# Row maxima turned by a DMA, inverse sums sooner, and a lead of 24 maxima in two parts, in a fused attention and feed-forward kernel

## The chip, the cores and the metric

The kernel runs on one core of one Trainium2 chip. The metric is the time of one execution on the device, in microseconds. Three runs of the kernel before gave 1391.77, 1393.59 and 1399.45 us; their median is 1393.59.

## What is computed

Eight sequences of 1024 rows and 256 columns pass through an attention layer and a feed-forward layer, each between two layer norms and added to its input:

```python
def reference(x, Wq, Wk, Wv, Wo, weight, alpha, bias):
    x = x + layernorm(attn(layernorm(x), Wq, Wk, Wv, Wo))
    w = ternary(weight) * alpha
    return x + layernorm(layernorm(x) @ w.T + bias)
# attn: 16 query heads of 16 columns, 4 key and value heads, rotary q and k,
#       softmax(q k' / sqrt(256)) v, then @ Wo
```

The softmax is whole: each of its 16 x 1024 rows per sequence has its maximum subtracted.

## The kernel before

**Stages.** All is written out by hand, one instruction stream for each engine, with semaphores between them. The work is cut into 16 **halves** (class `Half`): a sequence `b` and one half `qc` of its 512 query rows. A half has 32 **steps** `s`, four **groups** (one key head and its four query heads) of eight steps (`KT`), a step being 128 keys. `schedule` calls `half(h)` for each in order. Halves are counted from 0 here; the even ones have `qc` 0 and carry most of the next sequence's projections (`pro`), the odd ones carry its values (`pro1`). Ahead of half 0 lies the **lead** of 12 steps (s = -12 to -1) in which only maxima are made.

**A step.** TensorE makes the scores with keys on partitions, four matmuls of 128 x 512 (L1331) into a ring of three PSUM banks. ScalarE takes each out of the ring with an exponential (L1113). Two steps later (`LAG`) `values` multiplies the probabilities with `v_cols` (L1300), in two pieces of columns; where these stand in the step is told by `values_at`. The `pv` bank collects the eight steps of a group, and in step s % 8 = 2 ScalarE copies it to `heads` (`read_heads`, L1188); the next group's first values wait for that.

**Maxima.** A step also makes a twelfth-step-ahead share of the row maxima: two **units**, each two matmuls of 128 x 512 with queries on partitions (`maxima`, L1278) into one side of `smax`, and one reduction of 128 x 1024 by VectorE (`reduce_max`, L1719). A step's four places i are: unit 0's two matmuls at i = 0 and 1, unit 1's at i = 2 and 3. A unit's first matmul waits until the unit two before it is read, since both use one side. Score and maxima matmuls use different row halves of TensorE and run side by side.

**The way of the maxima to the scores.** When a group's 16 maxima are there, ScalarE writes their high part (`high_max`, L1132, step s % 8 = 4) and GpSimd the low part (`split_max`, L994 and L996). TensorE turns them (job "MT", L1454, at the end of step s % 8 = 5), ScalarE copies the result out of the ring to `max_rows` (L1086), and SyncE writes that into two rows of `q_rows` with two DMAs (L871). The scores of the next group wait for these at its first step (`max_loaded`), so that the subtraction is part of the matmul.

**The way of the sums.** SyncE moves `heads` out with two DMAs, `sums` and `pairs` (L813, L815, one semaphore), VectorE inverts the sums (L1726), SyncE stores the inverses and spreads them (L821, L828), GpSimd multiplies (`scale_heads`, L655 to L662). For a half's first pair of groups the steps are 22, 22 and 25, for the last pair 4, 4 and 7 of the next half. The output projection ("WO") follows in steps 8 to 12, the feed-forward one ("FF") in 25 to 28, GpSimd adds the bias behind it (L639), and norms run on VectorE and GpSimd between.

**The lead.** The 16 units of group 0 are halved for VectorE: `first_maxima` makes near - far in one bank and near in another, ScalarE takes the positive part of the one (L1123), and VectorE adds and reduces over 512 columns (L1716). The 8 units of group 1 are made as everywhere else.

Of the kernel before, what the change touches and what calls it, by code (L numbers as in the profile page):

```python
# [70 lines left out]
TURN = (-LEAD) % KT + 1  # L71
# [27 lines left out]
INVERT, SPREAD, SCALED = {22: 0, 4: -1}, {22: 0, 4: -1}, {25: 0, 7: -1}  # L99
# [43 lines left out]
class Half:  # L143


    def __init__(self, b, qc, scores=True, maxima=STEPS, turned=range(1, HKV + 1), pro=None, pro1=None,
# [27 lines left out]
        self.very_first = scores and not flush  # L174
        self.behind = 1 if scores and epi is not None else 0
# [23 lines left out]
    def jobs(self, s):  # L199
        out = [("MT", s // KT)] if self.turns(s) else []  # L200
# [12 lines left out]
    def values_at(self, s):  # L213

        kinds = [job[0] for job in self.jobs_behind(s, 1)]
        if kinds and kinds[0] not in ("XT", "VN"):
            return {3: ALL}
        return {1: (0, 1), 3: (1, 2)}

    def jobs_behind(self, s, i):  # L220

        if i == 1 and self.scores:
            return [job for job in self.jobs(s) if job[0] != "MT"]
        if i == 3:
            return [job for job in self.jobs(s) if job[0] == "MT" or not self.scores]
        return []
# [10 lines left out]
def sandwich_kernel(nc, x, wq, wk, wv, wo, wf, alpha, bias, rope_q, rope_k, out):  # L237
    ctx = ExitStack()
    with ctx:
# [12 lines left out]
        k_neg = sb("k_neg", [P, HALF], F16)  # L252
# [7 lines left out]
        max_parts = sb("max_parts", [P, 2, 2, MROWS, KVP * ST], F16)  # L260
        max_rows = sb("max_rows", [MROWS * G * ST, 2, P], F16)
# [96 lines left out]
        larger = probs[:, 3, 0, :]  # L358
# [31 lines left out]
        max_scaled = sem("max_scaled")  # L390
        max_loaded = sem("max_loaded")
        pv_step = sem("pv_step")
        heads_read = sem("heads_read")
        heads_moved = sem("heads_moved")
        inverted = sem("inverted")
# [251 lines left out]
        def scale_heads(eng, h, pair):  # L647

            eng.wait_ge(inv_spread, (h.pair0 + pair + 1) * 16)

# [27 lines left out]
        def between(eng, h, s):  # L678

            if s in SCALED and (h.scores if SCALED[s] >= 0 else h.flush):  # L680
                scale_heads(eng, h, SCALED[s])
# [32 lines left out]
        def _(eng):  # L714
# [91 lines left out]
            def move_heads(h, g):  # L806

                eng.wait_ge(heads_read, h.group0 + g + 1)
                at_least(eng, heads_moved, (h.group0 + g) * 32)
                if g % 2 == 0:  # L810
# [3 lines left out]
                   .then_inc(heads_moved, 16)  # L814
# [17 lines left out]
            def half(h):  # L832
# [9 lines left out]
                for s in h.steps:  # L842
# [31 lines left out]
                    if h.epi is not None and s == Y_TURN:  # L874
                        turn_act(h.epi[0] * 2 + h.epi[1])
                    if s in SPREAD and (h.scores if SPREAD[s] >= 0 else h.flush):
                        spread_inverses(h, SPREAD[s])
# [988 lines left out]
```

## Time and profile before

| | |
|---|---|
| median of the three runs | 1393.59 us |
| the profiled execution | 1392.4 us, of which the span of instructions is 1390.4 |
| instructions | 32411 |
| TensorE's granted clock, mean | 0.985 of 2.4 GHz |

The span runs from the first instruction of the program to the last; the 2.0 us around it are outside the profile. An engine's busy time counts its instructions of work, not its waits. TensorE's matmuls overlap, so that its busy time says little of how fast it is; the distance from one step's first matmul to the next step's is the better measure, and is what is used below.

### The profile page before, as it was taken

How to read it: one execution, taken by the hardware profiler on the slowest of the kernel's cores; microseconds unless marked ns; L12 is line 12 of the kernel's file. 1: busy time of each engine (PE TensorE's matmuls, PEld its weight loads, DVE VectorE, ACT ScalarE, POOL GpSimd, SP SyncE). 2: the span in 40 equal slices, each digit the busy share in tenths (PEclk: the TensorE clock that was granted, in tenths of full speed). 3: DMA queues.
4: the chain of work that ended last, by engine and by line, in shares of the span. 5: the costliest groups of instructions: out<-in, count | busy, mean ns of one | idle time of the engine just before them, and what ended most of it. 6: DMA issues, size and time to landing. Idle time of an engine off the chain costs nothing.

```text
span 1390.4 us, 32411 instructions
## 1 busy us (share of the span) xinstructions
PE 1354.2 (97%) x12632; PEld 400.1 (29%) x12632; DVE 1292.6 (93%) x1303; ACT 1219.3 (88%) x2430; POOL 778.9 (56%) x1048
## 2 busy tenths in 40 slices
PE   8899999999999999999999999999999999999997
PEld 6122222222222222222222222222222222222224
DVE  6899999999999999999999999999999999999845
ACT  3489999899999999999998999999999999999893
POOL 5633564757556575656637575465756546364243
PEclk9599999999999999999999999999999999999998
DMA  4222131612343131531316123441323313131111
GB/s 151 77 50 75 39 86 42 135 44 72 68 105 87 33 97 41 131 75 42 84 37 153 41 64 79 88 101 29 105 40 82 94 34 89 33 92 29 48 33 46
DMA packets 133324, 99.06 MB, mean 71 GB/s; under 512 B 78549, under 2 KB 119381, under 8 KB 131733
## 3 DMA queue, kind: packets, MB, share of 16 engines
q1 hardware_dynamic: 133028, 96.87, 28.1%
q8 instruction: 100, 1.64, 0.5%
q14 instruction: 52, 0.42, 0.1%
q10 hardware_dynamic: 144, 0.13, 0.0%
HBM read 46.01 MB, written 24.63 MB: 51 GB/s over the span
## 4 chain that ended last, share of the span: by engine, by line
PE 79%; DVE 7%; ACT 7%; POOL 2%; DMA 2%; issue 2%; SPq 1%; DVEq 0%; ACTq 0%; POOLq 0%
PE pv L1300 33%; PE smax L1278 31%; ACT probs L1113 5%; DVE row_max L1719 5%; PE ring L1537 3%; PE ring L1331 3%; PE ring L1501 3%; PE ring L1544 2%; ACT heads L1188 1%; PE ring L1483 1%; PE ring L1515 1%; DMA inv_rows<-inv_sums_dram 1%; ACT rot_in L1086 1%; DVE probs L1716 1%; DMA alpha_sb<-in_L_ffn_alpha 1%
## 5 line engine op out<-in xcount | busy, mean ns | idle before, releaser
L1719 DVE TENSOR_REDUCE row_max<-smax 128x1 f32<-128x1024 f32 x1008 | 1169.3, 1215 | 46.1 <-PE smax L1278 40.8
L1113 ACT ACTIVATE probs<-ring 128x512 f32<-128x512 f32 x2048 | 1100.7, 598 | 94.6 <-PE ring L1331 70.9
L1331 PE MATMUL ring<-q_rows,k_rows 50*128 50x512 f16 x2048 | 639.0, 384 | 1.9 <-DMA q_rows<-max_rows 1.8
L1300 PE MATMUL pv<-probs,v_cols 128*32 128x256 f32 (+1 forms) x7096 | 625.7, 424 | 6.1 <-ACT heads L1188 6.1
L1278 PE MATMUL smax<-k_rows,q_rows 48*128 48x512 f16 x2016 | 614.7, 385 | 7.6 <-DVE row_max L1719 4.1
L1278 PEld LDWEIGHTS smax<-k_rows,q_rows 48*128 48x128 f16 x2016 | 112.7, 94 | 458.7 <-DVE row_max L1719 245.1
L1300 PEld LDWEIGHTS pv<-probs,v_cols 128*32 128x32 f32 x7096 | 139.8, 108 | 345.7 <-issue 190.2
L1331 PEld LDWEIGHTS ring<-q_rows,k_rows 50*128 50x128 f16 x2048 | 131.7, 93 | 54.0 <-ACT probs L1113 47.6
L655 POOL TENSOR_TENSOR attnT<-pairs,inv_rows 128x512 f32<-128x512 f32 x31 | 39.5, 1275 | 186.8 <-DMA inv_rows<-inv_sums_dram 186.8
L994 POOL TENSOR_SCALAR row_unit<-row_max 128x16 f32<-128x16 f32 x64 | 16.7, 261 | 148.4 <-ACT max_parts L1132 148.0
L333 POOL TENSOR_SCALAR sf_nm<-sf_bn 128x4 f32<-128x4 f32 x15 | 3.4, 226 | 88.0 <-DVE sf_bn L1708 88.0
L1537 PE MATMUL ring<-wo_parts,attn_parts 128*128 128x256 f16 x360 | 50.3, 276 | 0.5 <-issue 0.4
L333 POOL TENSOR_SCALAR sy_nm<-sy_bn 128x4 f32<-128x4 f32 x15 | 3.5, 237 | 81.5 <-DVE sy_bn L1703 81.5
L639 POOL TENSOR_TENSOR act<-act,bias_sb 128x256 f32<-128x256 f32 x60 | 42.4, 728 | 1.1 <-ACT act L1177 1.1
L1086 ACT ACTIVATE rot_in<-ring 128x512 f32<-128x512 f32 (+1 forms) x43 | 24.4, 567 | 20.8 <-PE ring L1501 12.9
L1188 ACT ACTIVATE heads<-pv 128x512 f32<-128x512 f32 x64 | 38.5, 602 | 4.6 <-PE pv L1366 2.3
L626 POOL TENSOR_TENSOR res<-res,act 128x256 f32<-128x256 f32 x60 | 41.8, 728 | 0.0
L1501 PE MATMUL ring<-x_parts,wq_parts 128*128 128x512 f16 x168 | 41.1, 381 | 0.0
L1708 DVE BATCH_NORM_STATS2 sf_bn<-act 128x6 f32<-128x512 f32 x30 | 20.9, 697 | 21.6 <-POOL act L639 21.5
L1537 PEld LDWEIGHTS ring<-wo_parts,attn_parts 128*128 128x128 f16 x360 | 30.6, 98 | 29.5 <-issue 19.9
L662 POOL TENSOR_TENSOR attn_parts<-attnT,attn_parts 128x512 f16<-128x512 f32 x31 | 35.9, 1157 | 2.5
L645 POOL TENSOR_TENSOR res<-res,act 128x1024 f32<-128x1024 f32 x15 | 35.4, 2360 | 1.3
(226 smaller groups left out, 1040.7 us busy)
## 6 DMA issues: line engine op xcount, KB each, us to landing
q_stage_dram<-q_parts SPq DMA_DIRECT2D x48, 256.0 KB, 2.5
q_rows<-q_stage_dram SPq DMA_DIRECT2D x30, 384.0 KB, 5.6
res<-in_L_attn_x SPq DMA_DIRECT2D x16, 512.0 KB, 4.2
pairs<-heads SPq DMA_DIRECT2D x63, 128.0 KB
inv_rows<-inv_sums_dram SPq DMA_DIRECT2D x31, 256.0 KB
out<-res SPq DMA_DIRECT2D x15, 512.0 KB, 3.8
x_in<-in_L_attn_x SPq DMA_DIRECT2D x7, 1024.0 KB, 6.8
k_rows<-k_stage_dram SPq DMA_DIRECT2D x62, 96.0 KB, 2.9
```

The lines of the kernel that those rows point to most:

```text
L626: eng.tensor_tensor(res[:, t, :], res[:, t, :], act[:, t, :], ALU.add).then_inc(y_added, 1)
L639: eng.tensor_tensor(act[:, t, :], act[:, t, :], bias_sb[:, :], ALU.add).then_inc(biased, 1)
L655: eng.tensor_tensor(attnT[:, pair % DT, :], pairs[:, pair % DT, :], inv_rows[:, pair % DT, :], ALU.mult)\
L1086: eng.activation(dst, src, ACT.Copy, scale=unit).then_inc(ring_read, 1)
L1113: eng.activation(probs[:, s % PSLOTS, j, :], ring[:, (h.base + n) % RING, :], ACT.Exp, scale=score_unit).then_inc(ring_read, 1)
L1188: eng.activation(heads[:, g % 2, :], pv[:, :], ACT.Copy).then_inc(heads_read, 1)
L1278: mm = eng.matmul(smax[:, side, c, :], q_rows[at:to, qc, kv * KVP + jp, qt * P:(qt + 1) * P], k_rows[at:to, kv, c * 512:(c + 1) * 512], st ...
L1300: mm = eng.matmul(pv[j * VCOLS:(j + 1) * VCOLS, cols], v_cols[:, g, kt, :], probs[:, s % PSLOTS, j, cols], start=(kt == 0 and first == 0), ...
L1331: eng.matmul(ring[:, (h.base + n) % RING, :], k_rows[at:to, g, kt * P:(kt + 1) * P], q_rows[at:to, h.qc, g * KVP + j // 2, :], start=True, ...
L1501: mm = eng.matmul(dst[:, :], wq_parts[:, wm, dt, a[1], :], x_parts[:, xm, tiles, dt, :], start=(k + dt == 0), stop=(k == len(PRODUCTS) - 1 ...
L1537: mm = eng.matmul(dst[:, 0:D], at_part[:, a[0] * P:(a[0] + 1) * P], w, start=(k == 0), stop=(k == len(products) - 1))
L1719: eng.tensor_reduce(row_max[:, g % 2, at:at + 1], smax[:, side, :, :].rearrange("p c n -> p (c n)"), AX.X, ALU.max).then_inc(max_read, 1)
```

## The change

1. **Maxima turned by a DMA.** Job MT is gone from TensorE and ScalarE. SyncE turns both parts of the maxima with one transposing DMA from `max_cols` to `max_rows` (128 x 128, two bytes) at step s % 8 = 4, as soon as `split_max` is done, waits for it, and then issues the same two DMAs to `q_rows` as before. The spread of the last pair's inverses stands between the turn and that wait.
2. **Inverse sums sooner.** `sums` and `pairs` count on semaphores of their own. The last pair is inverted and stored at step 3 instead of 4.
3. **Heads scaled later.** The first pair's inverses are spread at step 25 instead of 22, and scaled at step 30 instead of 25, behind the bias sums; in the last half as before. `scale_heads` waits for `pairs` too.
4. **Values at i = 2.** In a group's first step of values (s % 8 = 2) with no projection in it, the first piece of the values stands behind i = 2 instead of i = 1.
5. **The lead.** All 24 units go the halved way, with a second row of `k_neg` made by ScalarE, and two scratch rows for VectorE instead of one.

The diff, cut to its core:

```diff
-TURN = (-LEAD) % KT + 1
+TURN = (-LEAD) % KT
...
-INVERT, SPREAD, SCALED = {22: 0, 4: -1}, {22: 0, 4: -1}, {25: 0, 7: -1}
+INVERT = {22: 0, 3: -1}
+SPREAD, SCALED = {25: 0, 4: -1}, {30: 0, 7: -1}
+SPREAD_LAST, SCALED_LAST = {22: 0, 4: -1}, {25: 0, 7: -1}
...
     def values_at(self, s):
...
-        return {1: (0, 1), 3: (1, 2)}
+        return {2 if s % KT == LAG and s < self.maxima else 1: (0, 1), 3: (1, 2)}
...
     def jobs(self, s):
-        out = [("MT", s // KT)] if self.turns(s) else []
+        out = []
...
+        max_cols = sb("max_cols", [P, 2, P], F16)
+        max_parts = max_cols[:, :, 0:MROWS * G * ST].rearrange("p a (r m n) -> p a r m n", r=2, m=MROWS)
+        max_rows = sb("max_rows", [P, 2, P], F16)
...
         def scale_heads(eng, h, pair):
             eng.wait_ge(inv_spread, (h.pair0 + pair + 1) * 16)
+            eng.wait_ge(heads_moved, (h.pair0 + pair + 1) * 2 * 16)
...
                     if h.turns(s):
+                        nth = h.group0 + s // KT + 1
+                        par = (s // KT + 1) % 2
+                        at_least(eng, max_loaded, (nth - 1) * 32)
+                        eng.wait_ge(max_split, (nth + 1) * 2)
+                        eng.dma_start_transpose(max_rows[:, par:par + 1, :], max_cols[:, par, :]).then_inc(max_turned, 16)
+                    if h.epi is not None and s == Y_TURN:
+                        turn_act(h.epi[0] * 2 + h.epi[1])
+                    if s in h.spread and (h.scores if h.spread[s] >= 0 else h.flush):
+                        spread_inverses(h, h.spread[s])
+                    if h.turns(s):
...
-                        eng.wait_ge(ring_read, h.done("MT", s // KT))
+                        eng.wait_ge(max_turned, (h.group0 + s // KT + 2) * 16)
...
-                    if h.lead and s + LEAD < KT:
+                    if h.lead:
                         take_above(s + LEAD)
+                        if s + LEAD == KT - 1:
+                            eng.wait_ge(k_loaded[1], 16 * 2)
+                            eng.activation(k_neg[0:SIDE + KROWS, 1, :], k_rows[0:SIDE + KROWS, 1, 0:HALF], ACT.Copy, scale=-1.0)\
+                               .then_inc(k_negated, 1)
...
                     for i, j in enumerate(h.order(s)):
-                        if h.lead and mg == 0:
+                        if h.very_first and s == 0 and i == 0:
+                            eng.wait_ge(lead_above, 2 * LEAD)
+                        if h.lead:
                             if i == 0:
-                                first_maxima(mkt)
+                                lead_maxima(mg, mkt)
...
             def reduce_max(h, g, unit):
                 eng.wait_ge(max_full, (h.group0 + g) * G * ST + unit + 1)
...
-                if h.lead and g == 0:
+                if h.lead:
...
             def invert(h, pair):
-                eng.wait_ge(heads_moved, (h.pair0 + pair + 1) * 2 * 32)
+                eng.wait_ge(sums_moved, (h.pair0 + pair + 1) * 2 * 16)
```

## Rows read from the trace of the kernel before

**Rows 1.** The page: busy time of each engine.
```profile
PE 1354.2 (97%) x12632; PEld 400.1 (29%) x12632; DVE 1292.6 (93%) x1303; ACT 1219.3 (88%) x2430; POOL 778.9 (56%) x1048
```

**Rows 2.** The page: the chain that ended last, by engine.
```profile
PE 79%; DVE 7%; ACT 7%; POOL 2%; DMA 2%; issue 2%; SPq 1%; DVEq 0%; ACTq 0%; POOLq 0%
```

**Rows 3.** Windows: one half; columns: window, length, busy time by engine, PEclk, DMA.
```profile
631.40:712.80 81.40, 81.22 (x774) 23.01 (x772) 78.36 (x73) 75.23 (x151) 54.40 (x74) 1.00 0.25 62
```

**Rows 4.** Groups by line: operation, shapes, count | busy, mean ns | idle before, releaser.
```profile
L1719 DVE TENSOR_REDUCE row_max<-smax 128x1 f32<-128x1024 f32 x1008 | 1169.3, 1215 | 46.1 <-PE smax L1278 40.8 <-issue 0.3
...
L1086 ACT ACTIVATE max_rows<-ring 32x128 f16<-32x128 f16 x64 | 16.3, 255 | 5.4 <-PE ring L1454 5.4
...
L1454 PE MATMUL ring<-ident_h,max_parts 128*32 128x128 f16 x64 | 14.1, 220 | 1.9 <-POOL max_parts L996 1.9
```

**Rows 5.** Timeline, TensorE, half 5, steps 22 and 23: start, length, line, count.
```profile
524.18 0.39 PE L1331 MATMUL ring<-q_rows,k_rows 50*128 50x512 f16 x1
...
525.50 0.39 PE L1331 MATMUL ring<-q_rows,k_rows 50*128 50x512 f16 x1
...
526.60 0.39 PE L1278 MATMUL smax<-k_rows,q_rows 48*128 48x512 f16 x1
```

**Rows 6.** Timeline, half 5, steps 23 to 28, VectorE's reduces and a step's start.
```profile
527.54 9.12 DVE L1719 TENSOR_REDUCE row_max<-smax 128x1 f32<-128x1024 f32 x8
...
536.51 0.39 PE L1278 MATMUL smax<-k_rows,q_rows 48*128 48x512 f16 x1
...
537.15 3.51 DVE L1719 TENSOR_REDUCE row_max<-smax 128x1 f32<-128x1024 f32 x3 [0.50 <-PE smax L1278]
```

**Rows 7.** Timeline, half 5, step 18, where a group's heads are read.
```profile
514.68 4.71 DVE L1719 TENSOR_REDUCE row_max<-smax 128x1 f32<-128x1024 f32 x4
...
515.04 0.39 PE L1331 MATMUL ring<-q_rows,k_rows 50*128 50x512 f16 x1
...
515.17 0.60 ACT L1188 ACTIVATE heads<-pv 128x512 f32<-128x512 f32 x1
...
516.39 0.39 PE L1278 MATMUL smax<-k_rows,q_rows 48*128 48x512 f16 x1
...
517.50 0.39 PE L1278 MATMUL smax<-k_rows,q_rows 48*128 48x512 f16 x1
```

**Rows 8.** Timeline: maxima split at steps 20 and 4, heads scaled, group 25 begun.
```profile
522.91 0.22 POOL L996 TENSOR_TENSOR max_parts<-row_unit,max_parts 128x16 f16<-128x16 f32 x1
...
561.32 0.22 POOL L996 TENSOR_TENSOR max_parts<-row_unit,max_parts 128x16 f16<-128x16 f32 x1
...
568.08 1.27 POOL L655 TENSOR_TENSOR attnT<-pairs,inv_rows 128x512 f32<-128x512 f32 x1 [6.54 <-DMA inv_rows<-inv_sums_dram]
...
568.44 0.39 PE L1331 MATMUL ring<-q_rows,k_rows 50*128 50x512 f16 x1
```

**Rows 9.** Timeline, SyncE: the inverses spread in half 6.
```profile
564.05 0.65 SPq L828 DMA_DIRECT2D inv_rows<-inv_sums_dram  x1
```

**Rows 10.** DMA issues of the page's kind: count, KB each, us to landing.
```profile
rot_in<-rot_in SPq DMA_DIRECT2D x28, 64.0 KB, 2.0
...
act_parts<-actT SPq DMA_TRANSPOSE x30, 3.2
x_parts<-xT SPq DMA_TRANSPOSE x28, 3.9
```

**Rows 11.** Waits: engine, line, releaser: us in total, times, longest.
```profile
PEld ring L1331 <- DMA q_rows<-max_rows: 2.6, 3, 2.1
```

**Rows 12.** Timeline of the lead and the first step.
```profile
47.42 0.69 DVE L1716 CUSTOM_DVE_ANT_0 probs<-smax,probs 128x512 f32<-128x512 f32 x1 [0.17 <-DVE row_max L1716]
...
48.29 0.69 DVE L1716 CUSTOM_DVE_ANT_0 probs<-smax,probs 128x512 f32<-128x512 f32 x1 [0.17 <-DVE row_max L1716]
...
50.94 0.22 POOL L996 TENSOR_TENSOR max_parts<-row_unit,max_parts 128x16 f16<-128x16 f32 x1
...
58.12 0.58 PE L1331 MATMUL ring<-q_rows,k_rows 50*128 50x512 f16 x1
```

More of the change, by code:

```diff
@@ L174, in __init__ @@
         self.very_first = scores and not flush
+        self.spread, self.scaled = (SPREAD_LAST, SCALED_LAST) if final else (SPREAD, SCALED)
         self.behind = 1 if scores and epi is not None else 0
@@ L217, in values_at @@
             return {3: ALL}
-        return {1: (0, 1), 3: (1, 2)}
+        return {2 if s % KT == LAG and s < self.maxima else 1: (0, 1), 3: (1, 2)}
     def jobs_behind(self, s, i):
[L222 to L226, printed above, removed]
+        return self.jobs(s) if i == (1 if self.scores else 3) else []
     def ring_free(self, n):
@@ L251, in sandwich_kernel @@
         q_parts = sb("q_parts", [P, 2, 2, 2, HALF], F16)
-        k_neg = sb("k_neg", [P, HALF], F16)
+        k_neg = sb("k_neg", [P, 2, HALF], F16)
         k_parts = sb("k_parts", [P, 2, HALF], F16)
@@ L357, in sandwich_kernel @@
         above = probs[:, 1, 0:RING, :]
-        larger = probs[:, 3, 0, :]
+        larger = probs[:, 3, 0:2, :]
         w_loaded = sem("w_loaded")
@@ L678, in between @@
         def between(eng, h, s):
-            if s in SCALED and (h.scores if SCALED[s] >= 0 else h.flush):
-                scale_heads(eng, h, SCALED[s])
+            if s in h.scaled and (h.scores if h.scaled[s] >= 0 else h.flush):
+                scale_heads(eng, h, h.scaled[s])
             if h.normed is not None and s in h.x_tiles:
@@ L873, in half @@
                                .then_inc(max_loaded, 16)
[L874 to L877, printed above, removed]
                     if h.scores and h.qc == 1 and s % KT == 0 and s > 0 and h.b is not LAST:
@@ L1128, in high_max @@
                 eng.wait_ge(max_read, (nth + 1) * G * ST)
-                if h.scores:
-                    eng.wait_ge(ring_full, h.done("MT", g - 3) if g >= 3 else h.base)
+                at_least(eng, max_turned, (nth - 1) * 16)
                 rows = row_max[:, par, :].rearrange("p (r n) -> p r n", r=2)
@@ L1138, in copy_jobs @@
                     eng.wait_ge(ring_full, h.done(*job))
-                    if kind == "MT":
-                        par = (a[0] + 1) % 2
-                        at_least(eng, max_loaded, (h.group0 + a[0]) * 32)
-                        move(max_rows[:, par, :], src[0:MROWS * G * ST, 0:P // 2].bitcast(F16))
-                    elif kind == "XT":
+                    if kind == "XT":
                         move(xT[:, a[0], a[1] * HALF:(a[1] + 1) * HALF], src)
@@ L1237, in prepare, with lead_maxima @@
                 eng.wait_ge(ring_read, at)
-            def first_maxima(part):
+            def lead_maxima(g, part):
                 if part == 0:
-                    eng.wait_ge(q_made, 2)
-                    eng.wait_ge(k_loaded[0], 16 * 2)
-                    eng.wait_ge(k_negated, 2)
-                units = (2 * part, 2 * part + 1)
-                rows = [q_rows[side * SIDE:side * SIDE + KROWS, 0, part // ST, part % ST * P:(part % ST + 1) * P] for side in (1, 0)]
-                keys = [k_rows[side * SIDE:side * SIDE + KROWS, 0, :] for side in (1, 0)]
-                minus = [k_neg[side * SIDE:side * SIDE + KROWS, :] for side in (1, 0)]
+                    if g == 0:
+                        eng.wait_ge(q_made, 2)
+                    else:
+                        eng.wait_ge(q_loaded[0], 16 * 2)
+                    eng.wait_ge(k_loaded[g], 16 * 2)
+                    eng.wait_ge(k_negated, 2 + g)
+                units = (g * G * ST + 2 * part, g * G * ST + 2 * part + 1)
+                rows = [q_rows[side * SIDE:side * SIDE + KROWS, 0, g * KVP + part // ST, part % ST * P:(part % ST + 1) * P]
+                        for side in (1, 0)]
+                keys = [k_rows[side * SIDE:side * SIDE + KROWS, g, :] for side in (1, 0)]
+                minus = [k_neg[side * SIDE:side * SIDE + KROWS, g, :] for side in (1, 0)]
                 for n in units:
@@ L1767, in half @@
                             for at in (0, SIDE):
[L1768 removed]
+                                eng.tensor_scalar(k_neg[at:at + KROWS, 0, :], k_rows[at:at + KROWS, 0, 0:HALF], -1.0, None, ALU.mult)\
                                    .then_inc(k_negated, 1)
```

37 lines of the change are left out of this document (17 added, 20 removed).

## The prediction

> **What bounds the kernel now.** I read the page first. TensorE is busy 97%, VectorE 93%, ScalarE 88% [rows 1], and TensorE has 79% of the chain that ended last [rows 2]. That invites the belief that whatever leaves TensorE is a gain in full. The window of one half says how thin that is: in 81.40 us TensorE is busy 81.22, VectorE 78.36, ScalarE 75.23 [rows 3]. VectorE is three microseconds behind being the bound itself, and the reader should look where those three lie.
>
> They don't lie in the plain steps. There TensorE starts a half step every 1.10 us [rows 5], also 1.11 from 516.39 to 517.50 [rows 7], so a step takes 2.21. VectorE, when nobody keeps it waiting, needs (9.12 - 1.22) / 7 = 1.13 for a unit [rows 6], 2.26 for a step. So VectorE falls behind by 0.05 in every plain step and recovers only where TensorE has a projection to do. I call the distance from a step's first matmul to its first reduce the **lag**. Fresh after a wait it is 537.15 - 536.51 = 0.64 [rows 6]. TensorE cannot begin a step until the first unit of the step before is read; with 1.2 for a reduce and 0.06 for the signal the lag can be 2.21 - 1.22 - 0.06 = 0.93, up to some 0.98 with the step it lengthens. Beyond that every step costs 2.26. VectorE's idle time before its reduces is 46.1 us in all [rows 4], about 2.9 a half, nearly all of it in the long steps.
>
> **The turn of the maxima, on TensorE and ScalarE.** The job costs 0.22 on TensorE and 0.255 on ScalarE [rows 4]; on the path it is seen in the next half step, 525.50 - 524.18 = 1.32 against 1.10 [rows 5], and some 0.03 in the step before, together 0.25. For 60 groups behind the lead that is 15 us if all comes through. It doesn't, by the lag: the job also gave VectorE that time to recover.
> - Steps 13, 14 and 29, 30 lie between long steps. Without the job the lag grows from 0.64 or 0.73 to at most 0.88. All of it comes through: 2 x 15 halves x 0.25 = -7.5.
> - Steps 5, 6 in odd halves stand behind the VN job in step 4, which resets the lag: 7 x 0.25 = -1.75.
> - Steps 5, 6 in even halves: from step 3 (lag 0.67) to step 9 VectorE has six steps and an inversion (0.26 more), 6 x 2.26 + 0.26 = 13.82, less the lag it may end with, 0.31, gives 13.51. The same stretch is 5 x 2.21 + 2.46 = 13.51 now. Nothing comes through, say -0.03 each.
> - Steps 21, 22: from step 19 to 26 VectorE has 7 x 2.26 + 0.26 - 0.36 = 15.7, against 7 x 2.21 + 0.29 = 15.76 now: -0.07 each, 15 times. Together with the former -1.3.
>
> That makes -10.5.
>
> **Values at i = 2.** Step 18 lets TensorE wait for `heads`: ScalarE ends it 0.73 after the step's start (515.77), the second pair of matmuls follows at +1.35 instead of +1.11, and the step takes 2.46 instead of 2.21 [rows 7]. With the piece behind i = 2, TensorE first wants to issue unit 1's first matmul at +0.43. But that one writes the side of `smax` that the step before's unit 1 holds, and VectorE reads it until 514.68 + 1.22 = 515.90, +0.86 [rows 7]. **The wait for ScalarE becomes a wait for VectorE.** From there I count 0.22 for the matmul pair, 0.11 to change over, 0.57 for the values, 0.33 and 0.57 again for the other half: 1.79. The step would take 0.92 + 1.79 = 2.71. And the lag is no longer cut at step 14: it arrives 0.16 larger, so 2.87, against 2.46: +0.41 for an odd half. In an even one, whose release comes 0.07 sooner, +0.34. In step 2 of even halves ScalarE ends later and the two waits lie closer: +0.06. Sum 7 x 0.41 + 7 x 0.34 + 7 x 0.06 = +5.7.
>
> **The turn as a DMA.** No row shows a single 128 x 128 turn. Bounds: a small copy within the chip's memory lands in 2.0 us, the turns of 128 x 1024 in 3.2 and 3.9 [rows 10]. I take 2.6, for it moves an eighth of the latter but is the same instruction. Then two DMAs to `q_rows`: 0.7 for the first issue, 2.0 to land. From the end of the split to the scores: 2.6 + 0.7 + 2.0 + 0.1 = 5.4. Where the split ends:
> - step 20, odd half: 523.13 [rows 8], with the next group 2 x 1.11 behind 526.60 [rows 5], at 528.8: 5.7 us. Even halves, read the same way, have 6.3. It holds by 0.3.
> - step 4: 561.54, group at 568.44 [rows 8]: 6.9. Steps 12 and 28 have 7 and more.
> - three groups have a GpSimd that is late (half 0 at 12, halves 14 and 15 at 20: 4.4 to 4.9 us): +1.4 in all.
>
> SyncE waits between the two, and behind it stand the turn of `act` (a microsecond and a half later, due four steps on), nothing else that is due.
>
> **Sums sooner, heads later.** The heads are out of `pv` 0.9 us into step 2 at the latest and a small copy lands 2.0 behind its issue [rows 10], so the sums are there at +3.0; VectorE comes to the inversion at the end of step 3, past +4.5, and doesn't wait. It costs what it did. The spread took 4.0 us from issue until GpSimd could use it, 564.05 to 568.08 [rows 9, 8], and the DMAs of the maxima stood behind it; they are the 2.6 us for which TensorE waited at a step's start [rows 11]. Issued a step sooner the spread is out of the way: -2.6, and the projection that waited for the heads in step 9 of a few halves -0.6. Scaling the first pair at step 30 moves 3 us of GpSimd from before the bias to after it; GpSimd then waits for statistics anyway. Nothing.
>
> **The lead.** Group 1's eight units cost 0.87 [rows 12] instead of 1.13 [rows 6] each: -2.1. They gain a copy of `k_neg` on ScalarE (0.6), with 0.5 of it on the path. The scores start at 58.12; they could at about 56.3. But the split ends at 51.16 whatever VectorE does, since GpSimd is busy before it [rows 12], and 51.16 + 5.4 = 56.6. I take -1.3, between 0 (the maxima's way is 1.5 slower) and -3.
>
> **Sum.** -10.5 + 5.7 - 3.2 + 1.4 - 1.3 = -7.9. The profiled execution was 1392.4, 1.2 below the median; from the median 1393.6 this gives 1385.7, and **I forecast 1385.5**.
>
> **A rule that speaks against the change.** For the same turn, 0.22 and 0.255 us on two engines stand against 2 to 3.9 us of a DMA [rows 4, 10]. The Trainium skill, VectorE: DVE Perf Modes, "The three transpose paths", gives 390 ns for TensorE and 1309 ns for the DMA, and its rules for kernel authors say to use TensorE where the result may go to PSUM. By 1.31 us instead of my 2.6 the late groups would cost 0.2 instead of 1.4, and nothing else in my sum would move, since TensorE's time here is dearer than latency. The rule is right where latency is short, and that is rival C.
>
> **Rivals.**
> - **A, VectorE leaves more room than I think**, and values at i = 2 find their bank free. Then 15 us of turns come through and 22 steps gain 0.2: -15 - 4.4 - 3.2 + 1.4 - 1.3 = -22, 1371; half of it, 1378. For it: TensorE's 79% of the chain [rows 2]. Against: 1.13 against 1.10 for a unit [rows 5, 6].
> - **B, VectorE takes all**: the lag is at its end also in steps 13 to 16, and the turns bring 4 instead of 10.5. -1.5, 1392. For it: 78.36 of 81.40 us busy, with the statistics in 16 and 17 [rows 3].
> - **C, the maxima come late**, the wait for a DMA taking the place of the job. It decides from a turn of 2.9 us on, where step 20 of odd halves has no slack. At 3.9, as the larger turns between other transfers [rows 10], the way is 6.7 and a wait of 1.0 in odd and 0.4 in even halves stands at step 24: +10, so 1395; at 4.5, with 0.6 more on each and 0.4 at step 8, +24, so 1410. Slower than before from a turn of 3.8 on.
> - **D, the lead gives nothing and the spread still stands in the way**: -7.9 + 1.3 + 2.6 = -4, 1389.5.
>
> **How the numbers follow.** Chances: forecast 0.44, A 0.22, B 0.14, C 0.14, D 0.06. The forecast's own range is 1381 to 1391. To hold 8 in 10 it must reach into A down to 1375 and take in B and D: 1375 to 1394. A measurement tells 0.5% from no change, here 7.0 us: faster means under 1386.6. Of the forecast's case I put 0.29 under that, with A 0.51. Same: 0.15 + 0.14 + 0.06 and 0.04 of C, 0.39. Slower, over 1400.6, is the rest of C, 0.10.
>
> **What would show it.** In the profile after: half steps of 1.10 where 1.32 stood, in steps 14 and 30, but VectorE named as releaser in steps 5 to 8 of even halves and in 22 to 25; step 18 at 2.7 to 2.9 with VectorE as the releaser of the maxima's matmul; a turn that lands in 2.0 to 3.2; no wait of TensorE for `max_rows` but in the three late groups; the first score near 56.8. The prediction is wrong if step 18 gets shorter than 2.46, or if waits for `max_rows` stand in every half.

## The result, and the profile after

The changed kernel takes 1380.98 us (median of four runs, 1380.48 to 1382.08), the kernel before beside it 1392.68 (1388.84 to 1399.45): a ratio of 0.993, 95% interval 0.9906 to 0.9954. That is 0.7% shorter, and under the 1386.6 from which the prediction said faster. The forecast was 1385.5, the range 1375 to 1394. In a later round of runs the same pair gave 1381.70 and 1389.65, 0.9932 (0.9918 to 0.9945); the median of the changed kernel repeats within a microsecond, the one before moves by three.

The profiled execution after took 1382.08 us, its span 1379.5, against 1392.4 and 1390.4 before. First the page: busy time, the chain by engine, the group of the reduces.

```profile
PE 1339.8 (97%) x12576; PEld 393.6 (29%) x12576; DVE 1283.3 (93%) x1311; ACT 1212.4 (88%) x2375; POOL 780.1 (57%) x1049
...
PE 56%; DVE 36%; POOL 3%; issue 2%; DMA 1%; SPq 1%; ACT 1%; DVEq 0%; POOLq 0%; ACTq 0%
...
L1730 DVE TENSOR_REDUCE row_max<-smax 128x1 f32<-128x1024 f32 x1000 | 1155.6, 1213 | 44.8 <-PE smax L1292 42.0
```

Against [rows 1] no engine's share looks different. The chain does: VectorE has 36% of it where it had 7% [rows 2]. It is now the engine that TensorE follows. One half in windows (half 7, columns as in [rows 3]):

```profile
627.96:708.97 81.01, 80.49 (x769) 22.51 (x766) 78.11 (x73) 74.58 (x147) 54.33 (x75) 1.00 0.25 63
```

The half is 0.39 shorter than in [rows 3], where the four jobs taken off TensorE would allow 1.0. Now the two places of the step by step argument, TensorE in half 5: steps 22 and 23, then step 18.

```profile
521.46 0.39 PE L1347 MATMUL ring<-q_rows,k_rows 50*128 50x512 f16 x1
...
522.56 0.39 PE L1347 MATMUL ring<-q_rows,k_rows 50*128 50x512 f16 x1
...
523.67 0.39 PE L1347 MATMUL ring<-q_rows,k_rows 50*128 50x512 f16 x1
...
524.78 0.39 PE L1347 MATMUL ring<-q_rows,k_rows 50*128 50x512 f16 x1
...
526.11 0.37 PE L1347 MATMUL ring<-q_rows,k_rows 50*128 50x512 f16 x1
```

The half step of 1.32 in [rows 5] is 1.10 (522.56 - 521.46). But the second half of step 23 is 1.33 (526.11 - 524.78): VectorE, which inverts sums at 524.53, is behind, and what the turn gave is mostly paid back one step later.

```profile
511.97 0.39 PE L1347 MATMUL ring<-q_rows,k_rows 50*128 50x512 f16 x1
...
513.03 0.39 PE L1292 MATMUL smax<-k_rows,q_rows 48*128 48x512 f16 x1 [0.46 <-DVE row_max L1730]
...
514.81 0.39 PE L1347 MATMUL ring<-q_rows,k_rows 50*128 50x512 f16 x1
```

Step 18 takes 2.84 instead of the 2.46 of [rows 7], and its second pair of matmuls waits 0.46 for VectorE, as the prediction said.

All steps of the two profiled executions can be compared, a step counted from its first score matmul to the next one's. Medians over halves 2 to 13, after less before, two steps taken together where two are named; steps that are not named differ by under 0.02:

| step | even halves | odd halves |
|---|---|---|
| 2 | +0.04 | 0 |
| 5, 6 | -0.16 | -0.25 |
| 7 | +0.07 | 0 |
| 13, 14 | -0.24 | -0.25 |
| 18 | +0.33 | +0.38 |
| 21, 22 | -0.25 | -0.25 |
| 23 | +0.19 | +0.19 |
| 29, 30 | -0.25 | -0.25 |

In step 7 of halves 2, 4 and 8 it is +0.14; in the other even ones of these a wait of the kernel before went at the same place.

### The profile page after: what moved, and what is told of

Its sections match the earlier page's. It is cut to its first block, busy times and chain, and to the rows that moved or that the text cites. A ratio compares the mean times of both kernels' runs of the same rounds, so it can differ in the third digit from the quotient of the medians.

```text
span 1379.5 us, 32310 instructions
## 1 busy us (share of the span) xinstructions
PE 1339.8 (97%) x12576; PEld 393.6 (29%) x12576; DVE 1283.3 (93%) x1311; ACT 1212.4 (88%) x2375; POOL 780.1 (57%) x1049
## 4 chain that ended last, share of the span: by engine, by line
PE 56%; DVE 36%; POOL 3%; issue 2%; DMA 1%; SPq 1%; ACT 1%; DVEq 0%; POOLq 0%; ACTq 0%
DVE row_max L1730 31%; PE pv L1314 23%; PE smax L1292 23%; PE ring L1553 2%; PE ring L1546 2%; PE ring L1347 2%; PE ring L1510 1%; DVE sa_bn L1708 1%; DVE sy_bn L1713 1%; DVE sx_bn L1699 1%; PE ring L1524 1%; PE ring L1501 1%; DMA alpha_sb<-in_L_ffn_alpha 0%; DMA max_rows<-max_cols 0%; PE ring L1492 0%
## 5 line engine op out<-in xcount | busy, mean ns | idle before, releaser
L1730 DVE TENSOR_REDUCE row_max<-smax 128x1 f32<-128x1024 f32 x1000 | 1155.6, 1213 | 44.8 <-PE smax L1292 42.0
L1347 PE MATMUL ring<-q_rows,k_rows 50*128 50x512 f16 x2048 | 632.0, 383 | 5.1 <-DMA q_rows<-max_rows 4.9
L524 POOL TENSOR_SCALAR act<-res,sy_nm,sy_rs 128x256 f32<-128x256 f32 x60 | 32.4, 553 | 1.6
```

Of the source, the lines that this page charges most:

```text
L1347: eng.matmul(ring[:, (h.base + n) % RING, :], k_rows[at:to, g, kt * P:(kt + 1) * P], q_rows[at:to, h.qc, g * KVP + j // 2, :], start=True, ...
L1730: eng.tensor_reduce(row_max[:, g % 2, at:at + 1], smax[:, side, :, :].rearrange("p c n -> p (c n)"), AX.X, ALU.max).then_inc(max_read, 1)
```

## The experiments

In every short diff "-" is the kernel named as the base. Differences of medians are taken against runs of the same chip.

### What VectorE leaves of the turns

All reduces of 1024 columns were cut to 960, in the kernel before and in the changed one, so that VectorE no longer limits. These two leave out the last 64 columns of every maxima tile.

```diff
-                                  smax[:, side, :, :].rearrange("p c n -> p (c n)"),
+                                  smax[:, side, :, :].rearrange("p c n -> p (c n)")[:, 0:960],
```

> The kernel before with every reduce of the maxima over 960 of its 1024 columns (64 of the keys are left out of each maximum). VectorE's unit drops by 64 columns, from 1.13 to about 1.06, so that it is faster than TensorE's 1.10 and no lag builds up. Theory L (VectorE's lag caps the gain of the turns): the steps 6, 14, 22, 30 keep their 2.42, for the job costs TensorE and ScalarE that whatever VectorE does; steps 5 and 23 to 25 fall to 2.21; under 1 us a half is gained, 3 to 10 us in all. A rival (VectorE sets the plain steps too): plain steps fall below 2.21 by 0.1, and over 30 us are gained.

> The changed kernel with the same shorter reduces (64 of the keys are left out of each maximum). Theory L: against the kernel before with the shorter reduces the turns now bring their whole 0.25 at each of the four places: steps 5 and 6, 13 and 14, 21 and 22, 29 and 30 all at 2.21 and step 23 at 2.21 instead of 2.44, that is -1.0 a half, -15 us, where with full reduces only half of it came through. Step 18 falls below 2.6, as the bank is released 0.15 to 0.3 sooner. If steps 7 and 23 stay at 2.36 and 2.44, it is not VectorE that takes the gain back but the wait for the turned maxima or for ScalarE.

Measured: 1387.10 and 1371.07, beside a kernel before of 1389.80 on that chip. Reduces alone give 2.7, a little less than the 3 to 10 expected; with the change they give 18.7. The reduce's group and half 7 in windows, first before with short reduces:

```profile
L1719 DVE TENSOR_REDUCE row_max<-smax 128x1 f32<-128x960 f32 x1008 | 1129.6, 1153 | 80.9 <-PE smax L1278 71.1 <-issue 0.4
```

```profile
631.23:712.63 81.40, 81.22 (x773) 23.01 (x770) 75.86 (x73) 75.25 (x151) 54.41 (x74) 1.00 0.24 62
```

and the change with them:

```profile
L1730 DVE TENSOR_REDUCE row_max<-smax 128x1 f32<-128x960 f32 x1000 | 1116.8, 1153 | 73.3 <-PE smax L1292 64.6
```

```profile
623.19:703.54 80.35, 80.34 (x768) 22.43 (x765) 75.60 (x73) 74.47 (x147) 54.42 (x74) 1.00 0.24 64
```

VectorE is 2.5 us lighter in both, yet the kernel before keeps its 81.40 while the changed one falls from 81.01 to 80.35. Between these two, steps 5/6, 13/14, 21/22 and 29/30 are each 0.25 shorter in every half from 1 to 13 (29/30 of half 3 by 0.47), and step 23 is at 2.21 but for half 8, where a late turn adds 0.37. So a job of TensorE's costs 0.25, sixty of them 15 us, and with full reduces VectorE takes a part back, in steps 5 to 7 of even halves and in step 23. Step 18 doesn't get longer here: with the values at i = 2 it is 0.03 and 0.07 shorter, where full reduces make it 0.33 and 0.38 longer. That wait is VectorE's too.

### Values at the first or the second job

```diff
-        return {2 if s % KT == LAG and s < self.maxima else 1: (0, 1), 3: (1, 2)}
+        return {1: (0, 1), 3: (1, 2)}
```

> The changed kernel with its part 4 taken back: the first piece of a group's first values stands behind i = 1 again. Theory V (the wait for ScalarE's heads became a wait for VectorE's reduce): step 18 goes from 2.80 (even halves) and 2.85 (odd) back to 2.46, the step 2 of even halves from 2.67 to 2.63; sum over 15 halves -5 to -6 us, so about 0.4% faster than the changed kernel, near 1375.5. Rival W (the longer step 18 comes from the larger lag that the missing turns leave, not from where the values stand): step 18 stays at 2.7 or more and the time stays within 1 us.

> The kernel before with part 4 alone. Theory V: step 18 grows from 2.46 to about 2.65 in even and 2.71 in odd halves (the release of the bank at +0.79 and +0.86, plus 0.06, plus 1.79), less than in the changed kernel because the turns at step 14 still cut the lag; step 2 of even halves +0.05; +3 to +4 us in all. If part 4 does what it is built for, step 18 shrinks below 2.46 and the kernel gains 3 us or more.

The second is the same line the other way round, alone in the kernel before. It measured 1393.58 against 1389.80, a ratio of 1.0036 (1.0018 to 1.0053), +3.8: step 18 goes up by 0.17 in even and 0.23 in odd halves, with this row in half 5 (TensorE):

```profile
518.20 0.39 PE L1278 MATMUL smax<-k_rows,q_rows 48*128 48x512 f16 x1 [0.30 <-DVE row_max L1719]
```

The change without it measured 1381.26, against 1375.5 expected; the unedited change, run later on the same chip, 1381.70. **The step did what was expected and the total didn't.** Step 18 is back at 2.46 in both kinds of half (-0.34, -0.38). But TensorE then reaches step 24, where the next group begins, a third of a microsecond sooner, and the maxima don't. Step 23 of odd halves is 0.06 longer, single late turns cost 0.4 to 1.0 in three halves, and in half 0 a turn landed after 3.82 instead of 2.27, TensorE waited 3.07, and then ran at its lower clock for 10.2 us:

```profile
101.73 0.54 PE L1347 MATMUL ring<-q_rows,k_rows 50*128 50x512 f16 x1 [3.07 <-DMA q_rows<-max_rows]
```

```profile
104.00:108.00 4.00, 4.00 (x26) 0.67 (x24) 2.45 (x2) 2.17 (x4) 0.00 (x0) 0.50 0.94 189
```

The third figure from the end is the granted clock. This profile is of the slowest of the kernel's five executions, 1385.12. **The place of the values had been buying slack for the turn.**

### The turn and the sums, each without the other

The first undoes the sums' part in the change, the second leaves nothing of the change but the turn (and the second scratch row of the lead), the third puts the sums' part alone into the kernel before, with its semaphore.

```diff
-INVERT = {22: 0, 3: -1}
-SPREAD, SCALED = {25: 0, 4: -1}, {30: 0, 7: -1}
+INVERT = {22: 0, 4: -1}
+SPREAD, SCALED = {22: 0, 4: -1}, {25: 0, 7: -1}
```

> The changed kernel with SyncE's three steps for the inverse sums at the places of the kernel before (inversion at 22 and 4, spread at 22 and 4, scaling at 25 and 7). Nothing is left out. Theory I (as in my prediction, where the spread in the turn's way held max_rows for 2.6 us in three odd groups and WO for 0.6): the store and the spread stand ahead of the turn in SyncE's queue again, and as max_rows now lands only 0.5 to 1.5 us ahead of its group in most groups, TensorE waits for it: 1 to 2 us in each half at step 20 or 4, so the median is 10 us or more above the unedited kernel of this chip. Rival J (the wait of the spread for the inverse is short, and the turn still comes in time in most halves): under 3 us in all, as the 2.6 + 0.6 of the kernel before; the median within 0.5 to 3 us above.

> The changed kernel with everything undone but the turn as a DMA (and the second semaphore for the sums): values at the first job, inversion at 22 and 4, spread at 22 and 4, scaling at 25 and 7, the lead of the kernel before. Nothing is left out. My sum priced the parts as if they could be added: turns -10.5 and late groups +1.4, so -9.1 for this one, 1380.5 beside a kernel before of 1389.65. Theory I (the parts hang on each other: with the spread ahead of the turn in SyncE's queue, the turn's longer way has no slack at step 4; undoing the sums alone cost 10.6 us): 1389 to 1392, no difference from the kernel before. Half way, 1385, would say that the values' place matters to the waits at step 4.

> The kernel before with the sums' part alone: a semaphore of their own, inversion stored at step 3 instead of 4, spread at 4 and 25, scaling at 7 and 30 (the last half as in the change). The turn stays TensorE's and ScalarE's. Nothing is left out. Theory D (my prediction): -3.2, the 2.6 us for which TensorE waited for max_rows and the 0.6 of step 9. Rival E (what the comparison of the two traces suggests: step 7, 8 and 9 of the last half -2.06, -0.46 and -0.94, steps 9 of halves 3 and 5, 29 of 11, 7 of 12): -5 to -6. Rival F (the last half's waits are one profile's, and the spread at 25 meets the bias sums): within 1 us of the kernel before.

| kernel | us | kernel before there | difference |
|---|---|---|---|
| change without the sums' part | 1392.26 | 1389.65 | +2.6 |
| turn alone | 1393.85 | 1390.58 | +3.3 (ratio 1.0025, 1.0009 to 1.004) |
| sums' part alone | 1385.43 | 1390.58 | -5.2 (0.9961, 0.9945 to 0.9977) |
| the change | 1381.70 | 1389.65 | -8.0 |

The turn alone makes the kernel slower, if anything. Taking the sums' part out of the change costs 10.6 us; putting it into the kernel before brings 5.2. **Neither has a price of its own.** Two places show how. In the change without the sums' part SyncE stores the inverses at step 4 ahead of the turn, and first waits for VectorE to make them (SyncE, half 5):

```profile
480.16 0.36 SPq L825 DMA_DIRECT2D inv_sums_dram<-inv_sums  x1
480.98 1.15 SPq L875 DMA_TRANSPOSE max_rows<-max_cols  x1
```

In most halves the turn is so issued 5.3 to 5.5 us ahead of its group instead of 6.6, and TensorE waits in step 7 of nearly every half, by 0.1 to 1.25. The other place is step 29. In half 3 of the same kernel, one row each of SyncE, GpSimd, VectorE and TensorE:

```profile
366.93 0.66 SPq L832 DMA_DIRECT2D inv_rows<-inv_sums_dram  x1
...
371.43 1.28 POOL L658 TENSOR_TENSOR attnT<-pairs,inv_rows 128x512 f32<-128x512 f32 x1 [9.19 <-DMA inv_rows<-inv_sums_dram]
...
376.33 0.70 DVE L1718 BATCH_NORM_STATS2 sf_bn<-act 128x6 f32<-128x512 f32 x1 [1.92 <-POOL act L641]
...
378.21 0.39 PE L1292 MATMUL smax<-k_rows,q_rows 48*128 48x512 f16 x1 [1.51 <-DVE row_max L1730]
```

GpSimd stands 9.19 us at the heads' scaling for a spread that SyncE issued at 366.93. The bias sums are behind it in its order, VectorE waits 1.92 for one of them with reduces behind that, and TensorE waits 1.51 for a reduce. Four engines, one late DMA. With the scaling behind the bias sums the chain is gone; the total wait of GpSimd for the inverses is 59.0 us in the changed kernel, 186.8 in the kernel before.

What the sums had cost in the kernel before is less clear. In the last half of its profile, SyncE, TensorE and the windows (third figure from the end: the granted clock):

```profile
1297.37 0.65 SPq L828 DMA_DIRECT2D inv_rows<-inv_sums_dram  x1
1298.06 1.36 SPq L871 DMA_DIRECT2D q_rows<-max_rows  x2
```

```profile
1301.95 0.39 PE L1331 MATMUL ring<-q_rows,k_rows 50*128 50x512 f16 x1 [1.82 <-DMA q_rows<-max_rows]
```

```profile
1299.00:1303.00 4.00, 2.18 (x24) 0.52 (x20) 2.29 (x3) 1.71 (x5) 1.78 (x2) 1.00 0.55 191
1303.00:1307.00 4.00, 4.00 (x28) 1.25 (x26) 3.08 (x3) 2.65 (x6) 1.25 (x2) 0.57 0.00 0
```

The wait is 2.2. Behind it, from 1303.6 to 1307.0, the granted clock is at its lower level, 1.2 GHz, and steps 8 and 9 are 0.46 and 0.94 longer for that. With the sums sooner all three are gone (-2.21, -0.44, -0.94). But more than half of it belongs to this one execution. The kernel before with the values at i = 2 keeps the old places of the sums, and in its profile the same group waits 0.96 and the clock stays up:

```profile
1303.60 0.39 PE L1331 MATMUL ring<-q_rows,k_rows 50*128 50x512 f16 x1 [0.96 <-DMA q_rows<-max_rows]
```

```profile
1307.00:1311.00 4.00, 4.00 (x31) 1.29 (x28) 3.25 (x4) 3.75 (x9) 0.00 (x0) 1.00 0.00 0
```

There steps 7 to 9 of half 15 are together 2.1 shorter than in the kernel before, with the short reduces 2.0, and the stalls of the kernel before in step 7 of halves 5, 6, 10, 12 and 14 and in step 29 of half 11 are missing in both. What a typical execution pays for the old places is therefore told by the medians alone, 5.2 (interval 3.2 to 7.7).

### A longer turn

```diff
                         eng.dma_start_transpose(max_rows[:, par:par + 1, :], max_cols[:, par, :]).then_inc(max_turned, 16)
+                        eng.wait_ge(max_turned, (nth + 1) * 32 - 16)
+                        eng.dma_start_transpose(max_rows[:, par:par + 1, :], max_cols[:, par, :]).then_inc(max_turned, 16)
```

The two other waits count by 32.

> The changed kernel with the turn of the maxima issued twice, the second after the first has landed: the way from the split to q_rows gets longer by one more turn (2.3 us from issue to landing in the earlier profiles), nothing is left out. It is the price of rival C, a turn of 4.6 instead of 2.3 us. Theory L (only the slack of each group counts): in the profile of the unedited kernel the maxima land ahead of their group by 1.05 us (step 20, odd halves), 1.5 (step 20, even), 0.85 to 1.6 (step 4), 2.0 (step 12) and 2.9 (step 28). With 2.35 more TensorE waits 1.3, 0.85, about 1.0, 0.35 and 0: some 2.4 a half, less 0.2 that VectorE no longer costs behind a wait, 15 to 16 halves: +33, a median near 1414, slower than the kernel before, with waits for max_rows in nearly every half. Rival S (the waits overlap with VectorE's lag or the transfers are taken up by later projections): under +15, 1397 or less. Rival T (SyncE falls behind, since its own waiting blocks loads): over +50.

Measured: 1463.72 us (1453.47 to 1470.89), a ratio of 1.053 (1.0482 to 1.0578). The waits, with total, times and longest, and SyncE ahead of one of them:

```profile
PEld ring L1349 <- DMA q_rows<-max_rows: 68.2, 52, 5.4
...
PE ring L1349 <- DMA q_rows<-max_rows: 52.6, 46, 4.9
```

```profile
718.39 1.13 SPq L875 DMA_TRANSPOSE max_rows<-max_cols  x1
720.68 1.41 SPq L877 DMA_TRANSPOSE max_rows<-max_cols  x1
723.26 1.37 SPq L887 DMA_DIRECT2D q_rows<-max_rows  x2
```

The slack theory is right for the median half: step 7 is longer by 1.00, step 15 by 0.53 to 0.73, step 23 by 0.87 in even and 1.30 in odd halves, where 1.0, 0.35, 0.85 and 1.3 were expected. It misses the total by 50 us, since the median half isn't the mean. Single waits reach 5.4, and after the one of the lead seven stretches at 1.2 GHz stand in or behind waits, 34 us in all. The longest, 10.2 us, follows the turns above:

```profile
724.00:728.00 4.00, 2.61 (x18) 0.54 (x16) 2.39 (x3) 1.46 (x3) 0.00 (x0) 0.74 0.54 105
728.00:732.00 4.00, 4.00 (x26) 0.67 (x24) 2.45 (x2) 2.17 (x4) 0.00 (x0) 0.50 0.49 135
```

Where such a stretch can be priced, 3.4 us of it lengthen the steps by 1.4 to 1.5 (below). By that an estimate of 14 of the 50 us is clock, the rest longer waits; no run separates them.

### The lead, and the best of what was tried

Two operations of the lead put elsewhere, then the same with the values at the first job again, then the change with the old lead:

```diff
                         root_out()
-                        ternary()
...
                         part_v()
+                        ternary()
...
-                        if s + LEAD == KT - 1:
+                        if s + LEAD == 3:
```

```diff
-                    if h.lead:
+                    if h.lead and s + LEAD < KT:
                         take_above(s + LEAD)
...
-                        if h.lead:
+                        if h.lead and mg == 0:
...
-                if h.lead:
+                if h.lead and g == 0:
                     n = g * G * ST + unit
```

> The changed kernel once more, unedited, on the chip on which the next three run, as the base that they are held against. Expected: a median of 1380 to 1382 us (1380.98 before), a ratio of 0.992 to 0.995 to the kernel before, step 18 at 2.80 and 2.85 us, step 23 at 2.44. In its lead GpSimd's split of the first maxima ends behind the three operations on FF's weights (47.63 to 52.11 us in the last profile) and TensorE starts the scores when the turn has landed.

> The changed kernel with two operations of the lead put elsewhere: GpSimd's three on FF's weights (1.57 + 1.56 + 1.27 = 4.4 us in the last profile) stand behind the split of the first maxima and not ahead of it, and ScalarE's negative of the keys (0.62 us) is taken two parts of the lead sooner. Nothing is left out. Theory P (the end of the lead hangs on the chain GpSimd's split, turn, max_rows): the split of the first group ends about 3 us sooner (near 49.7 instead of 52.7), so the turn lands before TensorE has written the last unit of the lead, whose wait of 2.60 us for it goes to what the lead itself lets through; the first score starts 1.5 to 2.8 us sooner and the median falls by as much against the unedited kernel of this chip. Rival Q (what stands behind the lead is bound elsewhere: VectorE must still take 24 units and then has a late start of its row maxima, or GpSimd's operations on the weights, now later, hold up the values): the first score moves by less than 0.5 us, or moves and half 0 gives it back in its first group; the median stays within 0.5 us.

> The changed kernel with both edits of the kernel before this one and with the values taken up at the first job behind the exponentials at every step, as in the kernel before. Nothing is left out. Theory V (ScalarE's third job ahead of the values costs TensorE at step 18): step 18 is back at 2.46 us in every half instead of 2.80 and 2.85, step 2 of the even halves at 2.63, and the median is 4.5 to 5.5 us under that of the kernel with the lead's edits alone. Rival M (what step 18 gives back is lost at step 23, whose maxima are then nearer to their deadline: in the earlier run of this edit step 23 of the odd halves went up by 0.06 and three halves lost 0.4 to 1.0 in late turns): the gain is 2 to 3.5 us. Rival N (no gain): the two medians lie within 0.5 us. If V and P hold both, this one has the shortest time of all that compute everything: 1373 to 1376.

> The changed kernel with the lead of the kernel before: ScalarE's positive part serves the eight units of the first group alone, the second group's are full reduces of 1024 columns. Nothing is left out. It is the worth of the last part of the change, which the traces hid, as the changed kernel's lead began 1.1 us later than the other's. Theory G (my prediction): the first score starts 1.3 us later than in the unedited kernel's run of this chip and the median is 1.3 us above, 1383.0. Rival H (the chain of GpSimd's split, turn and max_rows sets the end of the lead, and the second group's units don't lie on it): the first score starts within 0.4 us of the unedited kernel's, median within 0.5 us. Rival K (the 3.4 us for which VectorE had nothing to read at the end of the lead take up all its longer work, but half 0 shows it later): first score the same, half 0 longer by 1 to 2 us.

| kernel | us | difference to before there | ratio, 95% |
|---|---|---|---|
| the change again | 1381.70 | -8.0 | 0.9932 (0.9918 to 0.9945) |
| two operations moved | 1378.26 | -11.4 | 0.9909 (0.9894 to 0.9924) |
| and values at the first job | 1376.23 | -13.4 | 0.9899 (0.9884 to 0.9914) |
| old lead | 1381.28 | -9.3 | 0.9936 (0.9918 to 0.9953) |

**The old lead is as good.** From the first matmul of the lead to the first score it takes 22.80 us, the new one 22.84 and, in the first profile, 23.10; only the kernel before takes 24.55 (58.12 - 33.57). In the changed kernel's lead GpSimd and TensorE read:

```profile
47.63 1.57 POOL L966 TENSOR_SCALAR wf_tern<-wf_in,delta 128x512 f32<-128x512 f32 x1
49.19 1.56 POOL L968 TENSOR_SCALAR wf_neg<-wf_in,delta 128x512 f32<-128x512 f32 x1
50.84 1.27 POOL L971 TENSOR_TENSOR wf_tern<-wf_tern,wf_neg 128x512 f32<-128x512 f32 x1
52.07 0.28 POOL L1005 TENSOR_SCALAR row_unit<-row_max 128x16 f32<-128x16 f32 x1
52.44 0.22 POOL L1007 TENSOR_TENSOR max_cols<-row_unit,max_cols 128x16 f16<-128x16 f32 x1
```

```profile
57.76 0.61 PE L1347 MATMUL ring<-q_rows,k_rows 50*128 50x512 f16 x1 [2.60 <-DMA q_rows<-max_rows]
```

ScalarE had its part of these maxima at 48.93; the split stood behind three operations on FF's weights, and TensorE then waited 2.60. Eight cheaper units only lengthen that wait: with the old lead it is 0.93. With the three behind the split (and `k_neg` sooner, the two not told apart) the first score starts at 53.30 instead of 57.65, where 1.5 to 2.8 us were expected. Of these 4.4 us half 0 gives back 1.6: the stretch at 1.2 GHz that begins in the lead ended at 68.6 and 68.0 in the two, so more of the first steps ran in it.

The values at the first job then bring 2.0 of the 4.8 that step 18 and step 2 give back in its steps; again waits for late turns took the rest, 1.01, 0.37 and 0.21 in halves 7 to 9, and in half 0 this, TensorE's row and the windows around it:

```profile
95.73 0.39 PE L1347 MATMUL ring<-q_rows,k_rows 50*128 50x512 f16 x1 [3.06 <-DMA q_rows<-max_rows]
```

```profile
92.00:96.00 4.00, 0.94 (x12) 0.20 (x4) 1.29 (x2) 0.70 (x2) 0.00 (x0) 1.00 0.05 10
96.00:100.00 4.00, 4.00 (x31) 0.79 (x32) 2.51 (x3) 2.58 (x5) 0.00 (x0) 0.59 1.00 190
```

1376.23 is the shortest time of a kernel that computes everything, 5.5 under the change in the same round.

## Why the prediction held, and where it didn't

The direction, the range and the engine that would limit were right. The forecast was 4.5 us too long, and the sum says where. Terms in the profiled executions, from the comparison of steps:

| term | predicted | measured |
|---|---|---|
| turns, after what VectorE takes back | -10.5 | -10.1 |
| values at i = 2 | +5.7 | +4.8 |
| late groups | +1.4 | +0.7 |
| sums sooner, heads later | -3.2 | -5.8 |
| lead, to the first score | -1.3 | -0.4 |
| the end, behind the last step | 0 | -0.2 |
| sum | -7.9 | -10.9 (the terms, assigned step by step, give 11.0) |

The remaining 1.5 us lies around the profiles. The forecast put 1.2 on top of the profiled execution to get a median, less 0.2 in rounding, while the changed kernel's profiled execution is itself 1.1 above its median; the time outside the span grew by 0.6. The sums' term is measured against the one profile of the kernel before, and some 3.5 of its 5.8 us are missing in two other executions that have the sums at their old places (above).

**Turns: right, place by place.** The gain came through whole in 13/14, 29/30 and in 5/6 of odd halves (-0.25), not in 5/6 of even halves (-0.17, and +0.14 in step 7), and steps 21 to 23 keep -0.06. That came from one comparison, 1.13 us for VectorE's unit against 1.10 for TensorE's half step, and from following the lag to the next long step. The shortened reduces show that it is VectorE that takes the rest. Who went by the busy shares, 97% and 93%, would have said 15. Rivals A and B both fall by it.

**Values: right as a mechanism and in size (+0.33 and +0.38), a little less often.** In halves 14 and 15 step 18 was at 2.86 already, and nothing was added; half 12 went down by 0.22 there, which I didn't follow up. What I missed is its other side: it delayed TensorE by what the maxima lacked, so that in the total it costs 0.4 to 2.0, not 4.8.

**The DMA turn: right in size, wrong in its scatter.** It landed 2.3 after its issue (median of 64), where I took 2.6 from bounds of 2.0 to 3.9; five of the 64 took more than the 3.2 that I named, up to 3.88. The Trainium skill, VectorE: DVE Perf Modes, "The three transpose paths", has 1309 ns for it; the trace, from issue to landing, is a microsecond above that. Of the three groups named as late, two were (half 0 by 1.6, half 15 by 1.2); in half 14 the scores stand 0.1 behind. In both GpSimd had been late before: half 0 waited 1.7 us at step 13 for the split and now waits 1.6 at step 15, half 15 lost 0.7 in step 21. A wait that was there already had been put down as new. The one group of half 9 that waits, by 0.17, wasn't named. Rival C's mechanism is real, its price too low: I gave +24 us for a turn of 4.5, and two turns in a row cost 81 more than the change, each held against its kernel before, because I counted slack in a typical half and neither the single long waits nor the clock behind them.

**Sums: the failed step.** "-2.6, and the projection that waited -0.6" took the waits named `max_rows` on one row [rows 11] as the whole price. The part measured alone gives 5.2. In the two profiles compared, the clock's fall behind the wait of half 15 (1.4 us) is left out of my sum, and so are most of the shorter stalls in steps 7, 9 and 29 of seven other halves, 2.4 in all. That account holds for this one execution and not in general: as shown above, most of these stalls, the clock's fall and about half of the waits that I did count (1.4 of 2.6 us) are missing in other executions with the old places. Where the 5.2 lies in a typical one stays open. The text also had the edit wrong: what goes a step sooner is the store, while the spread stays in step 4, now behind the turn. I said "nothing" for the scaling behind the bias sums; once the turn is a DMA it isn't, as step 29 shows. Deeper than the size: I added prices that don't add. I had -10.5 + 1.4 = -9.1 for the turn, and alone it measures +3.3. Even beside the sums' part it is worth less: the change with the values at the first job is 8.5 under its kernel before, the sums' part alone 5.2, so an estimate from these two, each known to within some 2 us, leaves 3 us for the turn and the new lead.

**Lead: right number, wrong cause.** The lead got 1.45 shorter in the first profile (23.10 against 24.55), where I had 1.3, but I priced eight shorter units. They bring nothing: the change with the old lead is as good. The prediction did say that the split sets the end, and in the changed kernel it does. In the kernel before it was still VectorE, by a reduce of group 1 just ahead of the first score:

```profile
58.02 0.60 PE L1278 MATMUL smax<-k_rows,q_rows 48*128 48x512 f16 x1 [0.19 <-DVE row_max L1719]
```

The timelines show what took VectorE off that place. Its 16 units of group 0 started 0.87 apart, with an idle 0.17 between two [rows 12]; with the second scratch row they start 0.61 apart and without a gap, and the sixteenth ends 12.40 us behind the lead's first matmul instead of 15.42. This is read from traces; no run tells scratch row and turn apart. In the profiled execution the gain is mostly hidden (-0.4 in the table), for its lead began 1.09 later: a stretch at 1.2 GHz from 17.7 to 21.1, which the kernel before didn't have in its profile.

## What to carry to other kernels

Compare the time of one unit on the two busiest engines in a plain stretch, not their shares: the difference, followed to the next place where the slower one catches up, tells how much of a removed instruction comes through at each place. Before adding the prices of parts, ask of each whether it moves a deadline of another; here a DMA in the maxima's way cost 3 us alone and gained about as much once the queue ahead of it was cleared. Hold a stall of one profile against a second execution before pricing it. Count slack for a DMA by its slowest landings, and allow behind a wait of TensorE for what the clock may take.

## What the runs showed of the hardware

**Late turns go with instruction packets.** In nine profiled executions of kernels with this turn there are 576 of them, 385 with no packet of a queue of kind "instruction" in flight between issue and landing. All 385 landed within 2.4 us. Of the other 191, 83 took over 2.6, up to 3.93. Two turns of the change's second profile, the late one first:

```profile
q1 hardware_dynamic: 160, 0.03, 4.0%
q8 instruction: 1, 0.02, 2.1%
issues: line engine op xcount, KB each, median us to landing
max_rows<-max_cols SPq DMA_TRANSPOSE x1, 3.9
```

```profile
q1 hardware_dynamic: 160, 0.03, 6.7%
issues: line engine op xcount, KB each, median us to landing
max_rows<-max_cols SPq DMA_TRANSPOSE x1, 2.3
```

Same packets, same bytes, one packet of the instruction queue more. Several late ones stand at the same group in most of these kernels (half 9 at step 20 in all nine, half 3 at 12 and half 8 at 20 in seven). That the packet delays the turn is inferred from this; no run changed when such packets come.

**TensorE's clock can fall behind a wait for a DMA.** After waits of 2.2 us in the kernel before (half 15) and 3.06 in the best one (half 0) the granted clock went to 1.2 GHz, in both for 3.4 us, and the steps behind the wait took 1.4 and 1.5 us longer. After the wait of 3.07 in the change with the values at the first job it stayed there for 10.2 us, and steps 16 to 18 took 4.1 longer. After the wait of 1.22 in half 0 of the change it stayed at 2.4 GHz. The length of the wait alone doesn't tell: with two turns in a row the longest stretch follows a wait of 1.33 (at 725.8), and behind this one of 2.03 the clock stayed up:

```profile
641.69 0.39 PE L1349 MATMUL ring<-q_rows,k_rows 50*128 50x512 f16 x1 [2.03 <-DMA q_rows<-max_rows]
```
